# Half of a shared expert moved behind the routed experts, and every fourth routed expert gathered from float32

### What does this kernel compute?

```python
x = x + attention(layernorm(x))                     # 16 heads of 64, causal, latent rank 128
h = layernorm(x)
shared = silu(h @ sg.T) * (h @ su.T) @ sd.T         # 1024 -> 1024 -> 1024
w = softmax(h @ router.T)                           # 32 experts
top_w, top_idx = top_k(w, 6); top_w = top_w / top_w.sum()
y_e = (silu(h @ gate_e.T) * (h @ up_e.T)) @ down_e.T    # 1024 -> 512 -> 1024, each e
x = x + shared + sum over the chosen e of top_w[e] * y_e
```

### What does the change do?

- The shared expert runs for two token groups (8 to 15 of the 16 tiles) before the block loop, and for the other two after it, beside the combine. For that its bfloat16 weights (6.3 MB) and the transposed tokens of tiles 0 to 7 (2.1 MB) are stored to DRAM and loaded again near the end of the loop. The combine takes the tiles in another order, with three buffers instead of four, and adds the late shared rows itself.
- The experts 0, 4, 8, ..., 28 are not cast. 24 experts are, 22 in attention and 2 beside the normalisation; no cast is left in the loop.
- Each block issues two weight gathers of the whole row of 12288: one from the float32 weights, casting on the way, and one from the bfloat16 copy. One of them (or both) has only indices out of bounds. The bfloat16 gather waits for the float32 one of its block.
- Expert 0's weights are loaded without an index ahead of the loop. The SBUF layout is changed for all this, and the normalised rows get four buffers instead of three.

```diff
+SEQ_TB = (2, 3, 0, 1)
+NFRONT = 2
+ORDER = (8, 9, 10, 11, 0, 1, 2, 3, 12, 13, 14, 15, 4, 5, 6, 7)
...
 sync_program
+            if i == NBLK - 4:
+                SYN.wait_ge(b_down, NBLK - 3)
+                SYN.wait_ge(ws_out, 48)
+                SYN.dma_start(out=wgu_l[:, 0:8192], in_=d_ws[:, 0:8192]).then_inc(l_in[0], 16)
+            if i == NBLK - 3:
+                SYN.wait_ge(b_down, NBLK - 2)
+                SYN.wait_ge(xt_out, 16)
+                SYN.dma_start(out=x_l[:], in_=d_xt[:, :]).then_inc(l_in[1], 16)
+                SYN.dma_start(out=wgu_l[:, 8192:16384], in_=d_ws[:, 8192:16384]).then_inc(l_in[2], 16)
...
 pe_program
-        for tb in range(4):
+        for tb in range(NFRONT):
             for hc in range(8):
                 shared_gu(tb * 8 + hc)
...
-            TEN.wait_ge(gath_g[i % NSLOT], 16 * (i // NSLOT + 1))
+            if i == 0:
+                TEN.wait_ge(gath32[0], 16)
+            else:
+                TEN.wait_ge(gath[i % NSLOT], 16 * ((i - 1) // NSLOT + 1) if i % NSLOT else 16 * (i // NSLOT))
...
         block_down(NBLK - 1)
+
+        for tb in range(NFRONT, 4):
+            for hc in range(8):
+                shared_gu(tb * 8 + hc)
+            for tt in range(4):
+                shared_down(tb * 4 + tt)
...
 dve_program
+        def combine(u):
+            t = ORDER[u]
+            b0 = (u % 3) * 7168
+            VEC.wait_ge(c_x1[u % 3], 16 * (u // 3 + 1))
+            if t < 8:
+                for n in range(2):
+                    h = 2 * tile_of.index(t) + n
+                    VEC.wait_ge(s_down, h + 1)
+                    VEC.tensor_tensor(out=cb[:, b0 + n * 512:b0 + (n + 1) * 512], in0=pbB[:, n * 512:(n + 1) * 512],
+                                      in1=cb[:, b0 + n * 512:b0 + (n + 1) * 512], op=ALU.add).then_inc(s_add, 1)
+                VEC.drain()
+            VEC.wait_ge(c_in[u % 3], 96 * (u // 3 + 1))
             for k in range(6):
...
+        for u in range(16):
+            if u % 8 < 4:
+                shared_mul(16 + u // 8 * 8 + u % 4 * 2)
+                shared_mul(17 + u // 8 * 8 + u % 4 * 2)
+            combine(u)
...
 pool_program
+        CAST = [e for e in range(32) if e % 4]
+
+        def precast(n):
+            e = CAST[n]
+            if n >= 2:
+                GPS.wait_ge(pre[n % 2], 16 * (n // 2))
+            GPS.dma_start(out=d_wbf[n * 128:(n + 1) * 128, :].rearrange("p (a n) -> (p a) n", n=2048),
+                          in_=d_wall[e * 128:(e + 1) * 128, :].rearrange("p (a n) -> (p a) n", n=2048)
+                          ).then_inc(pre[n % 2], 16)
...
-        def gather_g(j):
+        def gather_f32(j):
             s = j % NSLOT
...
             GPS.indirect_dma_start(
-                out=wsl[:, s * WROW:s * WROW + 8192], out_offset=None,
-                in_=d_wg[0:min(j + 1, 32) * 128, :],
+                out=wsl[:, s * WROW:(s + 1) * WROW], out_offset=None, in_=d_wall[:, :],
+                in_offset=bass.IndirectOffsetOnAxis(ap=idx32[:, j:j + 1], axis=0),
+                bounds_check=last_row, oob_is_err=False).then_inc(gath32[j % 2], 16)
+
+        def gather_bf16(j):
...
+            GPS.wait_ge(gath32[j % 2], 16 * (j // 2 + 1))
+            GPS.indirect_dma_start(
+                out=wsl[:, s * WROW:(s + 1) * WROW], out_offset=None,
+                in_=d_wbf[0:last * 128, :],
                 in_offset=bass.IndirectOffsetOnAxis(ap=idxw[:, j:j + 1], axis=0),
-                bounds_check=last_row, oob_is_err=False).then_inc(gath_g[s], 16)
+                bounds_check=last_cast, oob_is_err=False).then_inc(gath[s], 16)
...
         for i in range(4, NBLK):
             if i + 3 < NBLK:
-                GPS.wait_ge(b_up, i)
-                gather_g(i + 3)
-            if i + 3 < NBLK:
                 GPS.wait_ge(b_tp, i)
                 gather_x(i + 3)
-            if i + 3 < NBLK:
+                gather_bf16(i + 2)
                 GPS.wait_ge(b_down, i)
-                gather_d(i + 3)
+                gather_f32(i + 3)
+        gather_bf16(NBLK - 1)
```

More of the change, by code:

```diff
@@ new lines, in build_nc @@
+    V_P = [at("V0", 114688, 6144, BF16), at("V1", 163840, 6144, BF16)]
+    wkvu = at("wkvu_sb", 126976, 2048, BF16)
+    yT = at("yT", 65536, 16384, BF16)
+    pT = at("pT", 155648, 4096, BF16)
+    rinv = at("rinv", 176128, 1024, F32)
+    wkvd = at("wkvd_sb", 176128, 1024, BF16)
+    absq = at("absq", 180224, 1024, BF16)
+    wout = at("wout_sb", 180224, 8192, BF16)
+    xtr = at("xtr", 180224, 8192, BF16)
+    ysb2 = at("ysb2", 196608, 2048, F32)
+    xns = at("xns", 196608, 4096, BF16)
+    xs8 = at("xs8", 65536, 8192, F32)
@@ new lines, in build_nc @@
+    xst = at("xst", 0, 16384, F32)
+    xn4 = at("xn4", 196608, 4096, BF16)
+    wgu = at("wgu", 98304, 16384, BF16)
+    xn2T = at("xn2T", 131072, 16384, BF16)
+    wdn = at("wdn", 163840, 8192, BF16)
+    smid_f = at("smid_f", 188416, 4096, BF16)
+    tA = at("tA", 65536, 512, F32)
+    tB = at("tB", 67584, 512, F32)
+    tC = at("tC", 69632, 512, F32)
+    tD = at("tD", 71680, 512, F32)
+    tCmp = at("tCmp", 73728, 1024, F32)
+    ohr = at("ohr", 77824, 2 * 768, BF16)
+    ohb = at("ohb", 80896, 2 * 1536, BF16)
@@ new lines, in build_nc @@
+    selp = at("selp", 87040, 768, BF16)
+    pf0 = at("pf0", 88576, 768, BF16)
+    pf1 = at("pf1", 90112, 768, BF16)
+    posf = at("posf", 91648, 96, F32)
+    posi = at("posi", 92032, 96, I32)
+    bif = at("bif", 92416, 96, I32)
+    rif = at("rif", 92800, 96, I32)
+    bff = at("bff", 93184, 96, F32)
+    rff = at("rff", 93568, 96, F32)
+    m8 = at("m8", 93952, 128, F32)
+    ebf = at("ebf", 94464, 128, F32)
+    cum0 = at("cum0", 96000, 48, F32)
+    cum1 = at("cum1", 96192, 48, F32)
+    nb32 = at("nb32", 96384, 32, F32)
@@ L166, in build_nc @@
+    bas = at("bas", 96512, 32, F32)
+    nbk = at("nbk", 96640, 32, F32)
+    rel3 = at("rel3", 65536, 128, I32)
+    rel3f = at("rel3f", 66048, 128, F32)
+    idxf = at("idxf", 66560, 128, F32)
+    slotf = at("slotf", 67584, 512, F32)
+    fbt = at("fbt", 69632, 128, F32)
+    relf = at("relf", 70144, 128, F32)
+    reli = at("reli", 70656, 128, I32)
+    nocast = at("nocast", 71168, 128, F32)
+    quad = at("quad", 71680, 128, F32)
+    ebi = at("ebi", 72192, 128, I32)
     wbytes = at("wbytes", 0, NSLOT * 2 * WROW, mybir.dt.uint8)
@@ L172, in build_nc @@
     ysb = at("ysb", 188416, 2048, F32)
-    cb = at("cb", 0, 4 * 7168, F32)
-    C0 = 200704
+    xg = at("xg", 196608, 4096, BF16)
+    wgu_l = at("wgu_l", 24576, 16384, BF16)
+    x_l = at("x_l", 57344, 8192, BF16)
+    wdn_l = at("wdn_l", 73728, 8192, BF16)
+    smid_l = at("smid_l", 90112, 4096, BF16)
+    cb = at("cb", 98304, 3 * 7168, F32)
+    C0 = 204800
     hss = at("hss", C0, 1024, BF16)
@@ L229, in build_nc @@
     ln_tp, ln_xT = sem("ln_tp"), sem("ln_xT")
-    xn_out = [sem(f"xn_out{s}") for s in range(3)]
+    xn_out = [sem(f"xn_out{s}") for s in range(4)]
     r_logit, r_shift, r_exp, r_sel = sem("r_logit"), sem("r_shift"), sem("r_exp"), sem("r_sel")
@@ L236, in build_nc @@
     x1_out = [sem(f"x1_out{g}") for g in range(3)]
-    gath_g = [sem(f"gathg{s}") for s in range(NSLOT)]
-    gath_d = [sem(f"gathd{s}") for s in range(NSLOT)]
+    ws_out, xt_out = sem("ws_out"), sem("xt_out")
+    l_in = [sem(f"l_in{i}") for i in range(4)]
+    gath = [sem(f"gath{s}") for s in range(NSLOT)]
+    gath32 = [sem("gath32_0"), sem("gath32_1")]
     xg_in = [sem(f"xg_in{s}") for s in range(4)]
@@ L243, in build_nc @@
     y_out = [sem("y_out0"), sem("y_out1")]
-    c_x1 = [sem(f"c_x1_{g}") for g in range(4)]
-    c_in = [sem(f"c_in{g}") for g in range(4)]
-    c_out = [sem(f"c_out{g}") for g in range(4)]
+    c_x1 = [sem(f"c_x1_{g}") for g in range(3)]
+    c_in = [sem(f"c_in{g}") for g in range(3)]
+    c_out = [sem(f"c_out{g}") for g in range(3)]
     c_add = sem("c_add")
@@ L278, in build_nc @@
     x1_group = [0] * 6 + [1] * 6 + [2] * 4
+    tile_of = [4 * SEQ_TB[i // 4] + i % 4 for i in range(16)]
     g3 = lambda ap: ap.rearrange("p (g e) -> p g e", g=16)
@@ L300, in sync_program, with x1_store @@
         SYN.wait_ge(av_done, END[27] + 1)
-        for t in range(9):
+        SYN.wait_ge(pj_mm, 8 * NTASK)
+        for t in range(16):
             x1_load(t)
[L303 to L308, removed]
+        def x1_store(t):
+            SYN.dma_start(out=d_yout[t * 128:(t + 1) * 128, :],
+                          in_=xst[:, t * 1024:(t + 1) * 1024]).then_inc(x1_out[x1_group[t]], 16)
         for t in range(16):
@@ L311, in sync_program @@
             SYN.dma_start(out=d_xn[t * 128:(t + 1) * 128, :],
[L312 to L316, removed]
+                          in_=xn4[:, (t % 4) * 1024:(t % 4 + 1) * 1024]).then_inc(xn_out[t % 4], 16)
+            if t < 8:
+                SYN.wait_ge(o_add, t + 1)
+                x1_store(t)
+            if t == 8:
+                SYN.wait_ge(ln_xT, 8)
+                SYN.dma_start(out=d_xt.rearrange("p (cc k) -> p cc k", cc=8),
```

(122 more changed lines are left out.)

239 lines of the change are left out of this document (103 added, 136 removed).

### What does the profiler show before the change?

One profiled execution on the slowest core, in us unless ns is written; L12 is line 12 of the kernel. 1 busy time (PEld: TensorE's weight loads), 2 busy tenths in 40 slices (PEclk: granted clock), 3 DMA queues, 4 the chain that ended last, 5 costly groups with the idle time before them and its releaser, 6 DMA issues.

```text
span 2379.0 us, 32844 instructions; the slowest of 8 cores (2356.7 to 2379.0 us)
## 1 busy us (share of the span) xinstructions
PE 1690.1 (71%) x9293; PEld 823.8 (35%) x9468; DVE 984.9 (41%) x1735; ACT 942.1 (40%) x1076; POOL 547.3 (23%) x565
## 2 busy tenths in 40 slices
PE   2568878787787898467898972199999999990000
PEld 1333333333333333233344431045545544550000
DVE  4754644636546325358722220022322222223555
ACT  3667877878778793310002220022222222220000
POOL 5000000000000000000004441045544444536440
PEclk8889999999999998779998995599999999995555
DMA  8899999999999482597216899988998888539997
GB/s 200 182 106 111 111 107 110 108 110 109 108 109 111 60 180 67 98 114 121 89 71 208 253 257 129 140 265 299 292 303 256 264 271 281 190 125 283 322 308 234
DMA packets 105841, 420.02 MB, mean 177 GB/s; under 512 B 39312, under 2 KB 39696, under 8 KB 94416
## 3 DMA queue, kind: packets, MB, share of 16 engines
q0 software_dynamic: 70544, 296.42, 68.1%
q1 hardware_dynamic: 35136, 121.48, 13.9%
HBM read 741.04 MB, written 188.22 MB: 391 GB/s over the span
## 4 chain that ended last, share of the span: by engine, by line
PE 45%; DMA 19%; DVE 11%; ACT 8%; issue 8%; another core or an unknown queue 3%; POOL 3%; DVEq 2%; ACTq 1%; SPq 0%; POOLq 0%
DMA xg<-xnrows,idxx 10%; PE pbS L607 7%; ACT pT L729 6%; PE pbS L429 6%; DMA cb<-ys,posu 6%; PE pbB L625 6%; PE pbB L631 6%; PE pbB L444 5%; PE pbS L477 3%; PE pbt L397 2%; PE pbt L588 2%; PE pbB L541 2%; DMA xs<-xp 2%; PE pbS L527 2%
## 5 line engine op out<-in xcount | busy, mean ns | idle before, releaser
L729 ACT ACTIVATE pT<-pbS 128x1024 bf16<-128x1024 f32 x544 | 534.1, 1021 | 87.0 <-PE pbS L429 80.6
L444 PE MATMUL pbB<-pT,V 128*128 128x512 bf16 (+3 forms) x1249 | 332.0, 356 | 32.6 <-DVE pT L902 19.5
L772 ACT ACTIVATE ysb<-pbS 128x1024 f32<-128x1024 f32 x127 | 130.1, 1024 | 556.6 <-PE pbS L607 556.6
L1170 DVE TENSOR_TENSOR hmb<-pbB,hss 128x512 bf16<-128x512 f32 x127 | 87.8, 692 | 389.3 <-PE pbB L631 389.3
L625 PE MATMUL pbB<-wbytes,xT 128*128 x974 | 239.9, 382 | 3.8 <-DVE xT L1162 1.6
L631 PE MATMUL pbB<-wbytes,xT 128*128 x1015 | 240.7, 380 | 0.1
L607 PE MATMUL pbS<-wbytes,hTb 128*128 x974 | 237.8, 387 | 3.4 <-ACT ysb L772 0.9
L1217 POOL DMA_DIRECT2D wgbf<-wallg x32 | 16.4, 514 | 815.1 <-DMA wdbf<-walld 758.0
L1260 POOL DMA_INDIRECT wbytes<-wdbf,idxw x127 | 125.8, 990 | 306.8 <-PE pbS L607 292.9
L1252 POOL DMA_INDIRECT wbytes<-wgbf,idxw x127 | 126.3, 995 | 278.6 <-issue 151.0
L588 PE MATMUL pbt<-idn,xg 128*128 128x128 bf16 x1016 | 79.4, 222 | 137.1 <-DMA xg<-xnrows,idxx 136.9
(11 more groups left out here) (192 smaller groups left out, 2173.4 us busy)
## 6 DMA issues: line engine op xcount, KB each, us to landing
wgbf<-wallg POOLq DMA_DIRECT2D x32, 2048.0 KB, 48.1
ys<-ysb SPq DMA_DIRECT2D x127, 512.0 KB
wdbf<-walld POOLq DMA_DIRECT2D x32, 1024.0 KB, 57.5
xs<-xp SPq DMA_DIRECT2D x32, 512.0 KB, 6.9
xst<-xp SPq DMA_DIRECT2D x16, 512.0 KB, 17.1
yout<-xst SPq DMA_DIRECT2D x16, 512.0 KB, 2.7
cb<-yout SPq DMA_DIRECT2D x16, 512.0 KB, 12.2
yout<-cb SPq DMA_DIRECT2D x16, 512.0 KB, 8.8
```

Source lines behind the costliest of these rows:

```text
L444: ins = TEN.matmul(pY[:, h * 512 + q0:h * 512 + q0 + w], V_P[hp % 2][:, kt * 192 + h * 64:kt * 192 + h * 64 + 128], pT[:, (s % 4) * 1024 + ...
L729: SCA.activation(out=pT[:, (s % 4) * 1024:(s % 4 + 1) * 1024], in_=pS[:, (s % 2) * 1024:(s % 2 + 1) * 1024], func=AF.Exp).then_inc(e_done, 1)
L772: SCA.activation(out=ysb[:, (i % 2) * 1024:(i % 2 + 1) * 1024], in_=pbS[:, (i % 2) * 1024:(i % 2 + 1) * 1024], func=AF.Copy).then_inc(b_y, 1)
```

### How long did it take before?

| what | value |
|---|---|
| time, 3 runs | median 2481.41 us (2376.76 to 2575.69) |
| the profiled execution | 2380.04 us, span 2379.0 us on its slowest core |
| PE busy / DVE busy / ACT busy / POOL busy | 71% / 41% / 40% / 23% |
| DMA, whole core | 420.02 MB, mean 177 GB/s |
| software queue (q0) | 296.42 MB, 68.1% of 16 engines' span |
| chain that ended last | PE 45%, DMA 19%, DVE 11%, ACT 8% |
| transfers of expert casts | 32 of 2048 KB (48.1 us to landing) and 32 of 1024 KB (57.5 us) |
| spans of the eight cores | 2356.7 to 2379.0 us |

### What was predicted before the run?

Until the block loop ends, TensorE or its transfers bound the kernel by turns; the last 239 us are transfers alone. Sum: 2379 - 65 (front) - 20 (casts) + 10 (tail) + 20 (loop) = 2324 us; predicted 2320 us, range 2235 to 2400.

### Did it help?

Run time went up by 6.9%.

The change makes the kernel slower: a median of 2546.99 us over 10 runs (2538.23 to 2632.46) against 2427.72 us for the kernel before (10 runs, 2376.14 to 2575.69); the ratio is 1.0695, with a 95% interval of 1.0671 to 1.0719. The medians contain executions in which the cores of one die ran longer; the ratios leave them out. The profiled executions span 2548.5 and 2379.0 us, 169.5 us apart.

The account below looks back on a forecast made before the run.

Parts of the forecast that it names:

- The front gets 65 us shorter: Ahead of the block loop: two of four shared-expert rounds (84 us) leave, routing tables come partly into the open; 65 us gained.
- 20 us more as two casts fewer stand beside the second normalisation: At the second normalisation: two casts instead of four, where TensorE waited 39.9 us; 20 us gained.
- The tail costs 10 us: In the combine: the shared half hides behind transfers; three buffers instead of four and more VectorE work cost 10 us.
- The four late casts lose some 150 us in the old loop: Block loop: some 150 us lost, most around 1370 to 1500 us where leftover casts fill the DMA engines; these casts go.
- Each of seven float32 gathers stalls TensorE 17 us: Block loop: a float32 expert takes 29 us, weights are asked for 15 us ahead; some 17 us stall each, 120 us in all.
- The bfloat16 gather follows the completion of the float32 one: Block loop: waiting for the float32 gather's completion costs about 2 us for each of 24 experts, 48 us.
- The slower outcome that the forecast named: Block loop: float32 stalls about 30 us each, bf16 gathers 4 us late, then about 2460 us; slower by over 2%: chance 0.20.
- a DMA share of 0.87: Block loop: the DMA share was 0.87 already, and seven float32 gathers add 126 us of DMA time.

### Why was the prediction wrong?

The forecast was 2320 us, faster; the kernel takes 2547 us and is 7% slower. The main cause is that each block now issues two whole-row weight gathers one behind the other, late: the first usually has nothing to fetch, and the second may go only when the first has completed. With that second gather alone left out, in a form without float32 experts, the time fell by 0.052 of the kernel before's, about 124 us. With the remaining gather then cut into gate/up and down parts at the same place, the span fell by 98.7 us more, and with the gate/up part issued earlier, as in the kernel before, by another 52.2 us. Float32 itself cost 57 us. These are prices in the order in which the parts were taken away; another order may share them out differently.

Point by point:

- *The front gets 65 us shorter, as two rounds of the shared expert (84 us) leave it and the routing tables come into the open, and 20 us more as two casts fewer stand beside the second normalisation.* The first was right, the second was not seen. Together they were 85 us; from 970 us to the loop it is 215 us against 284, 69 us, and TensorE's wait for the normalised rows is 43.8 us against 39.9. The stores of finished rows, the transposed tokens and the shared weights now stand there too; that these took the place of the casts is argued from the diff, not shown.
- *The tail costs 10 us.* Nearly right: 238 us against 233.
- *The four late casts lose some 150 us in the old loop, most of it around them, and that comes back.* Too large as far as the runs show it; no kernel took those casts alone away. TensorE's 136.9 us of waits for rows of x are gone from the changed loop, and with the old issue order and no cast the loop took 802 us, some 30 of them for extra gathers, against 889: some 115 us came back. And of the old loop's 150 us only 71 are TensorE's idle time between 1370 and 1500 us (busy 58.97 of 130 us), about half and not most.
- *Each of seven float32 gathers stalls TensorE 17 us, 120 us in all.* The size of the stalls came out, with luck: they took 14.58 to 19.33 us and 120.3 us together, while the forecast's own figures, a transfer of 29 us against a lead of 15 us, give 14 us each. (One transfer took 27.00 us, and another 2.11 us for the empty gather behind it.) But as a price of float32 it is too large by half. Taking float32 away gained 57 us, 8 us for each, as an ordinary gather in the same place stalls TensorE by 7.3 us too.
- *The bfloat16 gather follows the completion of the float32 one, 2 us for each of 24 experts, 48 us.* This is the step that failed, together with the next: the mechanism was named and its size was off. The pair costs 124 us. The 23 waits for weights away from the float32 experts took 5.41 to 10.74 us each, 167.7 us together. At one expert the empty gather's completion took 3.35 us and the bfloat16 gather went out 5.5 us after the slot in SBUF was free; the wait came off a lead that was already used up; and after each of the 30 waits the gate matmuls ran at or near half clock (3.17 to 3.57 us for eight instead of 1.73). By the windows, TensorE was busy 822 us in the changed loop and 775 us for the same matmuls with one gather cut in two.
- *Nothing was charged for fetching gate/up and down in one gather issued at the later of their two places.* This term was left out, and it is as large: 99 us for the one gather in place of two, 52 us for its place. The old kernel asked for two thirds of the weights first and could start on them; the changed one waits for all 3.15 MB, which took 13.08 us (the forecast had 11), with 11.9 us of TensorE's work in front and 5.5 us of them already spent. The forecast counted the lead of 2.5 blocks (15 us) against float32 alone and never against the ordinary gather.

The slower outcome that the forecast named, 2460 us, asked for bfloat16 gathers 4 us late and for stalls of 30 us because rows of x queue behind float32 weights. The first came true (at one expert change the gather went out 4.76 us after the empty one); the second did not: no stall was over 19.33 us, and TensorE waited for no rows of x in the loop.

Behind the failed steps lies one wrong picture: the danger was seen in a DMA share of 0.87, to which float32 adds. The changed loop has a share of 0.60. It is bound by when a transfer may start, and the share says nothing of that.

The Trainium skill, page "TensorE: Matmul & The Clock Gate", section "Part 1: The HAM clock gate", says that the array's default state is the throttled one and that activity releases it. By that, a wait costs more than its length, and the trace agrees: after a wait of 7.03 us the next eight matmuls took 3.57 us against 1.73.

### What carries over to other kernels?

For a prefetch, write down for the ordinary item, not the worst one, when its buffer comes free, what must happen before the issue, how long the landing takes, and how much work stands in front: here 5.5 + 13.1 us against 11.9 us. A gather that is skipped by its indices is not free when something waits for it: here it took 3.35 us with no transfer of weights ahead of it, and with one ahead it completed only after that one. Ask for the part that is needed first as a transfer of its own and as early as its own buffer allows; merging it with the rest cost 99 us and asking for it late 52 us, with the same bytes. When a loop gets slower while its DMA share falls, look for a transfer that starts late before you count bytes.

### What did the runs show of the hardware that was not expected?

An indirect gather whose indices are all out of bounds took 3.35 us from issue to completion at an expert change (2.11 us right behind a real one), and one issued during a real gather completed only after it (GpSimd waited 11.62 us). Two gathers of 8192 and 4096 columns in place of one of 12288 lowered TensorE's waits for weights from 148.0 to 23.6 us, and an additional GpSimd instruction of about 1 us per block did no harm: the span fell by 98.7 us. After each of 30 waits of 5.41 to 19.33 us TensorE took 3.17 to 3.57 us for eight matmuls that take 1.73 us at full clock. Half of the shared expert, 115.62 us of TensorE at a clock of 0.74, fitted into the combine at a price of 5 us.
